# Attention scores and row maxima on row halves of the array instead of the full height

## The diff under test

Each head now has its own stack of 48 rows plus 2 rows for its maximum (the two bf16 parts of the maximum; the spare rows up to 64 are zero on the q side and one on the k side). Even heads lie in rows 0 to 63, odd heads in rows 64 to 127 of the same tile; there are no zero blocks. Both kinds of matmul contract over 64 rows and stream 256 columns, two for each step and kind, issued in turn: score, maximum, score, maximum. The head of the scores and that of the maxima in one step lie in different halves. A step's two matmuls of a kind are now the two tiles of one head, not one tile of two heads. The waits for both banks stand ahead of all four matmuls.

```diff
-SLOTS = [(0, 0), (0, 1), (0, 2), (1, 0), (1, 1), (2, 0)]
+RUNS = [(0, 3), (1, 2), (2, 1)]
+SLOTS = sum(n for _, n in RUNS)
+LANES = P // 2 // HD
-CH = NT * PAIRS
+CH = NH
...
-        qst = [sb(f"qst{i}", [P, PAIRS, 2, S], BF16) for i in range(RING)]
+        qst = [sb(f"qst{i}", [P, PAIRS, S], BF16) for i in range(RING)]
...
+            def half(head):
+                r, o = divmod(head, 2)
+                return r, slice(P // 2 * o, P // 2 * (o + 1))
...
                         ge(pe, s_exp, n - 1)
-                        r, t = divmod(c, NT)
-                        te.matmul(ps_t[c % 2][:], kst[m][0:KROWS, r, t * P:(t + 1) * P],
-                                  qst[m][0:KROWS, r].rearrange("p o s -> p (o s)"), start=True, stop=True).then_inc(s_T, 1)
...
                         ge(pe, s_red, n - 1)
-                        for o in range(2):
-                            last = te.matmul(ps_s[c % 2][:, o * S:(o + 1) * S], qst[i][0:MROW, r, o, t * P:(t + 1) * P],
-                                             kst[i][0:MROW, r], start=True, stop=True)
+                    for t in range(NT):
+                        if f.scores:
+                            r, rows_o = half(c)
+                            scored = te.matmul(ps_t[c % 2][:, t * S:(t + 1) * S], kst[m][rows_o, r, t * P:(t + 1) * P],
+                                               qst[m][rows_o, r], start=True, stop=True)
+                        if maxima:
+                            r, rows_o = half(j)
+                            last = te.matmul(ps_s[c % 2][:, t * S:(t + 1) * S], qst[i][rows_o, r, t * P:(t + 1) * P],
+                                             kst[i][rows_o, r], start=True, stop=True)
```

```diff
-            def store(a, n, lo, hi):
-                for block in range(lo, hi):
-                    odd, i = divmod(block, len(SLOTS))
-                    first, second = SLOTS[i][0], PARTS + SLOTS[i][1]
-                    row = HROWS * odd + HD * i
-                    sp.dma_start(parts_s[n, :, row:row + HD].rearrange("w d r s -> (d r) w s"),
-                                 parts_v[P // 2 * odd:P // 2 * (odd + 1), n, first:second + 1:second - first]).then_inc(s_store, 16)
+            def store(n, which):
+                slot = 0
+                for a, count in RUNS:
+                    if which == 0:
+                        src = parts[:, n, 0, a].rearrange("p s -> p () s").broadcast_to([P, count, S])
+                    else:
+                        src = parts[:, n, 1, 0:count]
+                    sp.dma_start(qk_s[which, n, :, slot:slot + count], src).then_inc(s_store, 16)
+                    slot += count
...
-                    for odd in range(2):
-                        rows_o = slice(HROWS * odd, HROWS * (odd + 1))
-                        sp.dma_start(qst[i][rows_o, :, odd, :], parts_s[n, 0, rows_o]).then_inc(s_stack, 16)
-                    sp.dma_start(kst[i][0:MROW], parts_s[n, 1]).then_inc(s_stack, 16)
+                    for which, stack in enumerate((qst, kst)):
+                        lanes = qk_s[which, n].rearrange("(r l) i s -> (l i) r s", r=PAIRS)
+                        sp.dma_start(stack[(m + 3) % RING][:], lanes).then_inc(s_stack, 16)
```

More of the change, by code:

```diff
@@ L46 @@
 SCALE = float(HD) ** -0.5
-SLOTS = [(0, 0), (0, 1), (0, 2), (1, 0), (1, 1), (2, 0)]
+RUNS = [(0, 3), (1, 2), (2, 1)]
+SLOTS = sum(n for _, n in RUNS)
 PARTS = 3
-HROWS = len(SLOTS) * HD
-MROW = 2 * HROWS
-KROWS = MROW + 4
-CH = NT * PAIRS
+LANES = P // 2 // HD
+CH = NH
 TWO_ONES = 0x3F803F80
@@ L61 @@
 RING = 4
-STORES = 2 * len(SLOTS)
+STORES = 2 * len(RUNS)
 WQC = 3 * D + 2
@@ L75 @@
     "context turn": 10, "q, k": 11, "out": 12, "x turn": 12,
-    "x norm": 0, "context 1": 2, "max row": 6, "max store": 7, "h out": 9, "context 0": 11, "max load": 11,
+    "x norm": 0, "context 1": 2, "max row": 6, "max lanes": 7, "h out": 9, "context 0": 11,
     "context out": 11, "q out": 12, "k out": 13, "x out": 14,
@@ L85 @@
     "q, k": 8, "context turn": 11, "hidden 1": 10, "out": 13, "ffn 0": 15, "ffn 1": 15,
-    "context 1": 1, "x out": 5, "max row": 6, "max store": 7, "relu 0": 8, "q out": 9, "k out": 10,
-    "context 0": 11, "context out": 11, "relu 1": 13, "max load": 13,
+    "context 1": 1, "x out": 5, "max row": 6, "max lanes": 7, "relu 0": 8, "q out": 9, "k out": 10,
+    "context 0": 11, "context out": 11, "relu 1": 13,
     "last residual": 0, "last join": 3, "norm": 2, "vx": 3, "last norm": 6, "divide 0": 5, "divide 1": 7,
@@ L221, in program @@
         mod_s = nc.dram_tensor("mod_s", [B, 6 * D], F32, kind="Internal").ap()
-        parts_s = nc.dram_tensor("parts_s", [2, 2, MROW, PAIRS, S], BF16, kind="Internal").ap()
-        mrow_s = nc.dram_tensor("mrow_s", [2, 2, PAIRS, S], BF16, kind="Internal").ap()
+        qk_s = nc.dram_tensor("qk_s", [2, 2, P, LANES, S], BF16, kind="Internal").ap()
         pick_s = nc.dram_tensor("pick_s", [1, UF], U32, kind="Internal").ap()
@@ L279, in program @@
         prob = sb("prob", [P, 8, CW])
+        fill = prob[:, 0].bitcast(BF16).rearrange("p (w n) -> p w n", w=2)
         csb = sb("csb", [P, QUADS, S])
@@ L327, in program @@
         s_const = sem("s_const")
-        s_clear = [sem(f"s_clear{i}") for i in range(2)]
+        s_cleared = sem("s_cleared")
+        s_zero = sem("s_zero")
         s_csig = sem("s_csig")
@@ L353, in program @@
         s_mrow = sem("s_mrow")
-        s_mst = sem("s_mst")
         s_mld = sem("s_mld")
@@ L444, in load_wp @@
                              row_d[bass.ds(e, 1), D:].broadcast_to([P, 6 * D])).then_inc(s_wp, 16)
-            parts_v = parts[:].rearrange("p n w a s -> p n (w a) s")
-            def store(a, n, lo, hi):
-                for block in range(lo, hi):
-                    odd, i = divmod(block, len(SLOTS))
-                    first, second = SLOTS[i][0], PARTS + SLOTS[i][1]
-                    row = HROWS * odd + HD * i
-                    sp.dma_start(parts_s[n, :, row:row + HD].rearrange("w d r s -> (d r) w s"),
-                                 parts_v[P // 2 * odd:P // 2 * (odd + 1), n, first:second + 1:second - first]).then_inc(s_store, 16)
+            def store(n, which):
[7 more added lines that the diff above has]
+                    slot += count
             def body(f):
@@ L462, in body @@
                     alone(sp)
-                    ge(sp, s_stack, 48 * (a - 1))
-                    store(a, n, 0, 4)
+                    ge(sp, s_stack, 32 * (a - 1))
+                    store(n, 0)
                 if f.post == 'f':
@@ L467, in body @@
                 if f.stack:
-                    store(a, n, 4, STORES)
+                    store(n, 1)
                 if f.ahead == 'f':
@@ L473, in body @@
                     alone(sp)
-                    if isinstance(u, int) and u <= 0:
-                        sp.wait_ge(s_clear[min(a, 1)], max(a, 1))
                     sp.wait_ge(s_store, 16 * STORES * (a + 1))
-                    i = (m + 3) % RING
-                    for odd in range(2):
-                        rows_o = slice(HROWS * odd, HROWS * (odd + 1))
-                        sp.dma_start(qst[i][rows_o, :, odd, :], parts_s[n, 0, rows_o]).then_inc(s_stack, 16)
-                    sp.dma_start(kst[i][0:MROW], parts_s[n, 1]).then_inc(s_stack, 16)
+                    if isinstance(u, int) and a == 0:
+                        sp.wait_ge(s_zero, 32)
+                    for which, stack in enumerate((qst, kst)):
+                        lanes = qk_s[which, n].rearrange("(r l) i s -> (l i) r s", r=PAIRS)
+                        sp.dma_start(stack[(m + 3) % RING][:], lanes).then_inc(s_stack, 16)
                 if f.tail == 'f' and f.ts == 1:
@@ L513, in _ @@
             pool.wait_ge(s_const, 4)
[L514 to L517, removed]
             def bc(row):
@@ L636, in _ @@
             ch = Chain(act, c_act)
+            act.wait_ge(s_cleared, 1)
+            for which in range(2):
+                spare = qk_s[which, :, :, SLOTS:].rearrange("n p i s -> p n (i s)")
+                act.dma_start(spare, fill[:, which].rearrange("p n -> p () n").broadcast_to([P, 2, CW])).then_inc(s_zero, 16)
             act.wait_ge(s_c, 32)
@@ L657, in body @@
                         act.wait_ge(s_mT, q + 1)
-                        ge(act, s_mst, 16 * q)
+                        ge(act, s_mld, 32 * q)
                         a.activation(mrow[:], mT, ACT.Copy).then_inc(s_mrow, 1)
-                    if due(f.maxrow, "max store", c):
+                    if due(f.maxrow, "max lanes", c):
                         act.wait_ge(s_mrow, q + 1)
[L663 to L669, removed]
+                        for o in range(2):
+                            act.dma_start(qst[(m + 1) % RING][P // 2 * o + SLOTS:P // 2 * o + LANES],
+                                          mrow[2 * PAIRS * o:2 * PAIRS * (o + 1)]).then_inc(s_mld, 16)
                     if due(f.post, "context 1", c):
@@ L738, in _ @@
             ve.memset(lg[:], -3.0e38).then_inc(s_sil, 1)
```

(46 more changed lines are left out.)

## The computation

```python
qkv = jnp.einsum('bsh,oh->bso', xn, W_qkv) + b_qkv       # 16 heads, HD = 8
scores = jnp.einsum('bhqd,bhkd->bhqk', q, k) / sqrt(8)   # 256 x 256 for each head
probs = jax.nn.softmax(scores, axis=-1)
ctx = jnp.einsum('bhqk,bhkd->bhqd', probs, v)
...
expert_outs = jax.vmap(_encoder_layer, ...)(x, ...)      # own qkv, softmax, out, 2 layernorms, 128-512-128 FFN
return jnp.einsum('be,ebsd->bsd', gate_weights * mask, expert_outs)
```

## The kernel as it stood

| what | value |
|---|---|
| time, median of 3 (lowest to highest) | 983.93 us (982.86 to 986.18) |
| profiled execution, span | 983.3 us |
| TensorE busy | 885.0 us (90%) |
| VectorE busy | 738.0 us (75%) |
| ScalarE busy | 662.1 us (67%) |
| GpSimd busy | 561.2 us (57%) |
| 16 DMA engines, mean over the span | 132 GB/s |
| maxima matmuls L959, 96 rows x 256 columns | x1536, 301.8 us |
| score matmuls L947, 100 rows x 512 columns | x768, 295.7 us |
| VectorE maxima L834, 128x512 | x768, 678 ns each |
| ScalarE exponential L648, 128x512 | x768, 599 ns each |
| a unit, 100 to 260 us (attentions): 151 reductions, 16 a unit | 17.0 us |
| a unit, 600 to 628 us (experts): the same context matmuls at 601.08 and 619.60 us | 18.5 us |
| chain that ended last, by engine | PE 71%, DVE 10%, issue 6%, ACT 5% |

### Profiler output for the unedited kernel

How to read it: one execution, slowest core, us unless ns; L and a number is a source line. 1 busy time by engine, 2 the same in 40 slices (tenths; PEclk the granted TensorE clock), 3 DMA queues, 4 the chain that set the end, 5 groups by cost and what they waited for, 6 DMA issues and landing times.

```text
span 983.3 us, 26839 instructions
## 1 busy us (share of the span) xinstructions
PE 885.0 (90%) x7436; PEld 537.8 (55%) x7436; DVE 738.0 (75%) x1890; ACT 662.1 (67%) x1398; POOL 561.2 (57%) x835
## 2 busy tenths in 40 slices
PE   1378999999898899899999999999999999999983
PEld 0134554555455455466666666666666666666552
DVE  4187989899888887687788778778778778778532
ACT  0217787778767667677777777777777777776750
POOL 7656666666642434347647656656656656655454
PEclk9978999999999999899999999999999999999995
DMA  4833333333235335445546545646546546544120
GB/s 142 298 96 104 97 100 94 105 82 103 83 88 138 89 100 161 118 140 174 166 138 175 165 132 178 166 132 179 164 132 179 164 134 179 160 129 143 48 82 11
DMA packets 158708, 129.47 MB, mean 132 GB/s; under 512 B 15620, under 2 KB 142724, under 8 KB 158612
## 3 DMA queue, kind: packets, MB, share of 16 engines
q1 hardware_dynamic: 154580, 126.87, 45.5%
q10 hardware_dynamic: 4032, 1.58, 0.6%
HBM read 87.70 MB, written 40.68 MB: 131 GB/s over the span
## 4 chain that ended last, share of the span: by engine, by line
PE 71%; DVE 10%; issue 6%; ACT 5%; POOL 3%; DMA 2%; SPq 2%; ACTq 1%; DVEq 1%; POOLq 0%
PE ps_c L931 17%; PE ps_t L947 15%; PE ps_s L959 13%; PE ps_f L1054 6%; PE ps_f L1048 6%; PE ps_m L1033 3%; PE ps_p L999 3%; DVE nmax L834 3%; PE ps_p L1009 2%; ACT prob L648 2%; PE ps_m L977 2%; SPq L454 1%; DVE xn L778 1%; DVE xh L778 1%; ACT qk L709 1%
## 5 line engine op out<-in xcount | busy, mean ns | idle before, releaser
L834 DVE TENSOR_REDUCE nmax<-ps_s 128x2 f32<-128x512 f32 x768 | 513.2, 678 | 154.7 <-PE ps_s L959 149.6
L648 ACT ACTIVATE prob<-ps_t 128x512 f32<-128x512 f32 x768 | 444.9, 599 | 207.7 <-PE ps_t L947 197.7
L959 PE MATMUL ps_s<-kst,qst 96*128 96x256 bf16 x1536 | 301.8, 279 | 14.1 <-DVE nmax L834 8.7
L947 PE MATMUL ps_t<-qst,kst 100*128 100x512 bf16 x768 | 295.7, 386 | 7.1 <-ACT prob L648 5.0
L959 PEld LDWEIGHTS ps_s<-kst,qst 96*128 96x128 bf16 x1536 | 141.8, 99 | 146.2 <-DVE nmax L834 48.9
L931 PE MATMUL ps_c<-prob,vx 128*32 128x256 f32 x3072 | 207.3, 388 | 0.0
L947 PEld LDWEIGHTS ps_t<-qst,kst 100*128 100x128 bf16 x768 | 74.4, 97 | 106.6 <-issue 51.1
L931 PEld LDWEIGHTS ps_c<-prob,vx 128*32 128x32 f32 x3072 | 81.2, 109 | 69.4 <-issue 28.7
L547 POOL TENSOR_TENSOR rem<-qk,parts 128x512 f32<-128x512 f32 x48 | 55.5, 1157 | 97.7 <-ACT parts L710 97.7
L1048 PE MATMUL ps_f<-y1T,wp 128*128 128x256 f32 x256 | 68.2, 390 | 2.5 <-ACT hid L685 1.9
L723 ACT ACTIVATE csb<-ps_c 128x512 f32<-128x512 f32 x96 | 57.5, 599 | 18.3 <-PE ps_c L931 17.8
(11 more groups left out here) (131 smaller groups left out, 1140.7 us busy)
## 6 DMA issues: line engine op xcount, KB each, us to landing
parts_s<-parts SPq DMA_DIRECT2D x576, 64.0 KB, 2.1
wp<-wp_d SPq DMA_DIRECT2D x32, 579.0 KB, 3.9
qst<-parts_s SPq DMA_DIRECT2D x96, 192.0 KB, 3.6
kst<-parts_s SPq DMA_DIRECT2D x48, 384.0 KB, 4.4
rows<-row_d SPq DMA_DIRECT2D x32, 384.0 KB, 4.4
wq<-wq_d SPq DMA_DIRECT2D x32, 193.0 KB, 2.3
mod<-mod_s SPq DMA_DIRECT2D x16, 384.0 KB, 7.2
bv<-row_d SPq DMA_DIRECT2D x32, 64.0 KB, 3.2
```

The lines of the kernel that those rows point to most:

```text
L648: a.activation(prob[:, c % 8], ps_t[c % 2][:], ACT.Exp, scale=SCALE).then_inc(s_exp, 1)
L834: ve.tensor_reduce(nmax[:, (m if c >= LAG else m + 1) % 2, t, 2 * r:2 * r + 2], ps_s[c % 2][:].rearrange("p (h k) -> p h k", h=2), AX.X, A ...
L947: te.matmul(ps_t[c % 2][:], kst[m][0:KROWS, r, t * P:(t + 1) * P], qst[m][0:KROWS, r].rearrange("p o s -> p (o s)"), start=True, stop=True ...
L959: last = te.matmul(ps_s[c % 2][:, o * S:(o + 1) * S], qst[i][0:MROW, r, o, t * P:(t + 1) * P], kst[i][0:MROW, r], start=True, stop=True)
```

## Forecast, written ahead of the run

The prediction took TensorE to bound the expert units before the change and VectorE to take over after it. Gains of 70 us (experts), 13 (attentions) and 7 (start) gave 984 - 90 = 894, with imperfect overlap 898 us, range 865 to 950.

## On the chip

The edit saved 3.6% of the run time.

The changed kernel takes 949.0 us (median of 4 runs, 946.1 to 950.5) against 984.1 us: a ratio of 0.9635, with a 95% interval of 0.9611 to 0.9658. It is 35 us faster, less than half of the 86 us that were forecast. Its profiled execution has a span of 944.3 us.

A forecast was written before the change was run, and what follows sets the result against it.

The forecast's parts named there:

- the two halves of the array work side by side: Score and maxima matmuls of each step: neighbours in different row halves and banks overlap, as the context matmuls do.
- About 0.25 us a step, 3 us a unit less, so that TensorE's own work falls from 18.5 to about 15.5 us among the experts: Score and maxima steps, 16 a unit: overlapping pairs cut a 0.22 + 0.22 us step to about 0.25 us.
- VectorE takes over among the experts, at 16.3 us a unit: Expert units: VectorE, needing about 14.4 us, sets the pace with gaps; 2.2 us less in each of 32 units, 70 us.
- 16.1 us a unit among the attentions: Attention units: from 17.0 us, VectorE needing about 15.3 us; 0.9 us less in each of 14 units, 13 us.
- 13.5 us for TensorE's own work among the attentions: Attention units: TensorE's own work falls to about 13.5 us, which is VectorE's or less.
- 7 us at the start, from fewer stores: Start, at least two units: six stores and one load fewer save some 4 us a unit, less larger loads; 7 us net.
- The rival, halves that do not overlap at 1005 us: Score and maxima steps: columns unchanged, extra weight load and wait, 0.03 us x 768 steps more; 1005 us, slower chance 0.08.

## Afterwards

### Why the prediction was wrong on size

The direction was right, the size was not: 898 us were forecast, 86 us less than before, and 949.0 came, 35 us less. The stated range of 865 to 950 holds it by 1 us, which is the width of the range and no merit of the sum. The main cause: among the expert units, where TensorE is busy for nearly the whole time (59.63 of 60 us), the steps of score and maxima matmuls became 2.4 us a unit shorter, but the full-height groups of matmuls between them became 1.5 us longer, and the prediction put that at nothing.

- **That the two halves of the array work side by side** held. Score and maxima matmuls start within 0.01 us of each other; with both put into the same half, a step grew from 0.32 to 0.54 us and the kernel from 949.0 to 1057.4 us. The Trainium skill, "TensorE: Matmul & The Clock Gate", Part 3, says that matmuls in distinct row groups run at once, some 4 ns apart. The trace agrees (601.153 and 601.156 us).
- **About 0.25 us a step, 3 us a unit less, so that TensorE's own work falls from 18.5 to about 15.5 us among the experts:** this is the step that failed. A step that is followed by a full-height group takes 0.32 us, and the groups became 0.1 to 0.2 us longer each: the second FFN matrix 1.98 instead of 1.79 us, the q and k projection 1.06 instead of 0.87, the v projection 0.64 instead of 0.45. In the kernel before, the weight load of such a group started 0.11 us ahead of its own matmul, under the matmuls of the step; behind half-height matmuls it starts 0.20 us after the last of them started, and the next step's load is not ahead of its matmul either. Per expert unit the steps saved 2.4 us and the groups took 1.5 us back, so TensorE's work fell only to about 17.4 us (59.63/60 of the unit's 17.56, an estimate). With the score and maxima matmuls of the changed kernel at full height, and otherwise only the exponential's scale and values altered, the same three groups returned to 1.79, 0.87 and 0.45 us, which shows that the half-height neighbours are the cause. The same section of the Trainium skill says that a weight load overlaps running matmuls only when its row group differs, and in its description of the mechanism it also lets a load into the background weight buffer be pulled ahead. In the kernel before, full-height loads did start under full-height matmuls (607.00 us, with the matmuls running from 606.88), so by the measurement a row group in common is not enough to hold a load back; here the wait came at a passage between layouts.
- **That VectorE takes over among the experts, at 16.3 us a unit,** did not happen. TensorE stayed at 59.63 of 60 us. With a reduction of half the keys (0.42 instead of 0.68 us) the expert unit stayed at 17.5 us. The unit fell by 0.96 us instead of 2.2, and units 17 to 46 gave 28.9 us where 70 were forecast for the 32 expert units.
- **16.1 us a unit among the attentions** was too low: units 0 to 10 gave 1.5 us in all, where 13 were forecast for 14 units. VectorE was already busy for 54.01 of 60 us there. With the wait for VectorE moved behind the first score matmul, units 0 to 10 took 190.8 us against 190.5; halving the reductions brought the unit from 16.9 to between 16.2 and 16.5 us and the kernel to 930.9 us. Which chain sets the rest is open: the chain that ended last runs there mostly through issue time and small GpSimd operations, which no run altered. Units 11 to 16 lost 6.4 us; why stays open. The forecast of 13.5 us for TensorE's own work among the attentions doesn't follow from its numbers either: 56.20 of 60 us in a unit of 17.0 is 15.9 us, and 3 less is 12.9.
- **7 us at the start, from fewer stores,** became 2.2. The first maxima matmul came at 45.4 instead of 49.3 us, but 2.9 of these 3.9 us were won before the first store was issued: VectorE's steps on the modulation rows took 2.8 us (8.99 to 11.83) where they took 5.7 (9.00 to 14.74), in a stretch in which GpSimd no longer clears the stacks, which fits but was not isolated. Fewer stores cut the issuing, but the stores' landing took 6.2 us on the chain instead of 2.1. VectorE's reductions for the first units then set the pace.
- **The rival, halves that do not overlap at 1005 us.** Its own terms, 0.03 us in each of 768 steps, give 984 + 23 = 1007. With everything else changed and the matmuls at full height the kernel took 999.9 us, so its price for the extra weight loads and the waits, 23 us, was near the 15 that were measured. With half-height matmuls in one and the same half it took 1057.4 us: the rival too left out what the groups lose next to half-height matmuls.
- **Left out of the sum altogether:** what the other parts of the change cost. The 999.9 us at full height are 15 us more than the kernel before, so the halves are worth 51 us by themselves, their passages already taken off.

### What to carry to other kernels

Packing small matmuls into halves of the array pays for the pair that overlaps, and is charged for at each passage to and from a full-height matmul: count the passages, and price each by whether the weight load behind it was hidden before. Here a full-height group alone between two half-height steps cost 0.15 to 0.2 us more, about half of it at each end. Steps that are packed back to back, without a group between, keep more of the gain (two steps in 0.54 us, where a step with a group behind it takes 0.32), as far as the engines that empty the banks keep up: three such steps in a row held a wait of 0.8 us for ScalarE. Where another engine was at 90% of the stretch, the change brought next to nothing (0.2 us a unit).

### What the runs showed of the hardware that was not expected

- Next to half-height bf16 matmuls, a full-height f32 group took 0.15 to 0.2 us longer (0.22 to 0.37 for a pair of transposes, 1.79 to 1.98 for 16 records), while the context matmuls, which use 32 columns each, stayed at 1.00 us a group in every kernel. Part of their passage was already paid in the kernel before: there a step ahead of them took 0.53 us, and one ahead of a full-width group 0.44.
- The lengthening does not depend on whether the halves overlapped: 1.98 us for the second FFN matrix with both kinds in one half as with them in two.
- Matmuls in different halves don't keep the program's order. With both kinds of a step in one half, the first matmul of the next step, in the other half, started 0.014 us after the first of this step (710.451 and 710.465 us), though three matmuls of this step stand before it in the program; they started at 710.57, 710.68 and 710.79. The Trainium skill, "TensorE: Matmul & The Clock Gate", Part 3, says that matmuls start and end in the order of the program. This trace differs in the starts, and the measurement decides; ends are modelled in the profile and show nothing here.
- A low granted clock at the start cost no time that shows. The changed kernel and the same kernel with only the wait for VectorE moved had a mean granted clock of 1.00 and 0.66 in their first 100 us, and the first exponential stood at 75.0 us in both.
